# Two interleaved streams through the retention layers, with the weight splitting shared by ScalarE and GpSimd

**Profile.** How to read it: one execution, slowest core, us unless ns; L and a number is a source line. 1 busy time by engine, 2 the same in 40 slices (tenths; PEclk the granted TensorE clock), 3 DMA queues, 4 the chain that set the end, 5 groups by cost and what they waited for, 6 DMA issues and landing times.

```text
span 832.2 us, 10197 instructions
## 1 busy us (share of the span) xinstructions
PE 651.9 (78%) x3652; PEld 522.3 (63%) x3665; DVE 528.7 (64%) x1081; ACT 248.4 (30%) x414; POOL 175.0 (21%) x142
## 2 busy tenths in 40 slices
PE   3778879984899999993649964997795289678985
PEld 3566767563788888882437653775574267456763
DVE  5632636427677867768674476656567954767884
ACT  1422424512332322320222222323332043135432
POOL 7400600064000000008391007006300400270000
PEclk9765979985799999998678566999797789879997
DMA  7272752020013434342020001001200100010001
GB/s 215 65 154 92 188 89 78 3 77 0 3 52 128 123 87 132 101 152 63 1 76 26 2 1 55 9 1 52 76 2 1 51 1 1 4 46 1 1 1 51
DMA packets 44821, 46.99 MB, mean 56 GB/s; under 512 B 6612, under 2 KB 35940, under 8 KB 44648
## 3 DMA queue, kind: packets, MB, share of 16 engines
q1 hardware_dynamic: 44152, 44.80, 19.0%
q0 software_dynamic: 624, 1.61, 0.8%
HBM read 40.94 MB, written 5.32 MB: 56 GB/s over the span
## 4 chain that ended last, share of the span: by engine, by line
PE 21%; DVE 20%; issue 5%; ACT 5%; POOL 1%; ACTq 0%; DVEq 0%; POOLq 0%
PE PS L1254 4%; PE PS L1256 4%; PE PS L1255 4%; PE PS L1632 3%; PE PS L1645 2%; DVE XN L806 2%; DVE nv L825 2%; DVE stats L793 1%; PE PS L1302 1%; DVE QKL L1141 1%; DVE nv L824 1%; DVE WT L1211 1%; PE PS L1260 1%; DVE QKH L1140 1%; ACT QKH L765 1%
## 5 line engine op out<-in xcount | busy, mean ns | idle before, releaser
L1254 PE MATMUL PS<-HH,WFH 128*128 128x512 f32 x244 | 97.4, 399 | 0.0
L1255 PE MATMUL PS<-HL,WFH 128*128 128x512 f32 x244 | 96.2, 394 | 0.0
L1256 PE MATMUL PS<-HH,WFL 128*128 128x512 f32 x244 | 96.0, 394 | 0.0
L413 POOL TENSOR_TENSOR WFH<-RAW,zeros 128x512 fp32r<-128x512 f32 (+2 forms) x22 | 28.6, 1300 | 173.4 <-PE PS L1256 111.0
L1302 PE MATMUL PS<-ident,XN 128*128 128x128 f32 x112 | 22.8, 371 | 49.8 <-DVE XN L806 49.7
L413 POOL TENSOR_TENSOR WAH<-RAW,zeros 128x512 fp32r<-128x512 f32 (+1 forms) x12 | 10.8, 900 | 239.8 <-DMA RAW<-in_L_attn_Wq 177.7
L1254 PE MATMUL PS<-QKH,WFH 128*128 128x512 f32 x96 | 41.7, 434 | 22.1 <-DVE QKL L1141 15.6
L1256 PEld LDWEIGHTS PS<-HH,WFL 128*128 128x128 f32 x244 | 46.6, 191 | 10.0
L1254 PEld LDWEIGHTS PS<-HH,WFH 128*128 128x128 f32 x244 | 46.6, 191 | 9.7
L1255 PEld LDWEIGHTS PS<-HL,WFH 128*128 128x128 f32 x244 | 46.7, 191 | 9.5
L1302 PEld LDWEIGHTS PS<-ident,XN 128*128 128x128 f32 x112 | 19.0, 196 | 53.2 <-issue 38.8
(11 more groups left out here) (254 smaller groups left out, 1696.6 us busy)
## 6 DMA issues: line engine op xcount, KB each, us to landing
RES<-cw_scr SPq DMA_DIRECT2D x32, 256.0 KB, 3.2
RAW<-in_L_ffn_we SPq DMA_DIRECT2D x48, 128.0 KB, 2.2
RAW<-in_L_attn_W SPq DMA_DIRECT2D x16, 256.0 KB, 2.7
QS<-q_scr SPq DMA_DIRECT2D x16, 128.0 KB, 2.8
KS<-k_scr SPq DMA_DIRECT2D x16, 128.0 KB, 3.5
RAW<-in_L_ffn_ws SPq DMA_DIRECT2D x12, 128.0 KB, 5.5
DT<-in_L_wmod POOLq DMA_DIRECT2D x1, 1536.0 KB, 9.6
DT<-in_decay SPq DMA_DIRECT2D x1, 1536.0 KB, 8.0
```

The source lines that it names most:

```text
L413: g.link(pool.tensor_tensor(hi, raw, zeros[:].to_broadcast(raw.shape) if len(raw.shape) == 2 else zeros[:].unsqueeze(2).to_broadcast(raw.s ...
L1254: pe.matmul(dst, wh, xh, start=start, stop=False, skip_group_check=True)
L1255: pe.matmul(dst, wh, xl, start=False, stop=False, skip_group_check=True)
L1256: return pe.matmul(dst, wl, xh, start=False, stop=stop, skip_group_check=True)
```

**Starting point.**

| | before |
|---|---|
| median of 3 runs | 835.92 us (835.42 to 838.0) |
| the profiled execution's own time | 833.96 us |
| its span in the profile | 832.2 us |
| PE (matmul) busy | 651.9 us, 78% |
| DVE busy | 528.7 us, 64% |
| ACT busy | 248.4 us, 30% |
| POOL busy | 175.0 us, 21% |

**Task.**

```python
# h = layernorm(x) * (1 + ca) + sa, then L = 2 layers of:
for i in range(L):
    xn = layer_norm(x, ln_gamma, ln_beta)
    ret = msr(xn, Wq[i], Wk[i], Wv[i], Wg[i], Wo[i], gn_gamma[i], gn_beta[i], D) + x
    rn = layer_norm(ret, ln_gamma, ln_beta)
    ffn = jax.nn.gelu(rn @ W1[i] + b1[i]) @ W2[i] + b2[i]
    x = ffn + ret
# msr: scores = (q k^T) * D (8 heads, no softmax); y = group_norm(scores v); silu(xn @ Wg) * y @ Wo
# then, after a gated residual and a second modulated layernorm:
h = silu(x @ w_gate) * (x @ w_up); out = sparsify_2to4(h) @ w_down
```

**Patch.** The two halves become two streams with tiles, PSUM banks (four each) and semaphores of their own; the lists of TensorE, ScalarE and VectorE for the last expert group, both layers and the MLP are written out, with the work of the two halves interleaved. ScalarE rounds the weights of block 1 and GpSimd forms their rests. GpSimd forms the inverse roots of the layer norms with one add and one power; VectorE's `rsqrt`, left for the group norm, is shorter. ScalarE computes GELU twice, once rounded into `QK1H` and once in full; VectorE only subtracts. The first modulation of block 1 and the centring of Wv move from GpSimd to VectorE. The diff, cut to its core:

```diff
-        QS = sb("QS", [P, 4, 4, S], F32R)
-        KS = sb("KS", [P, 4, 4, S], F32R)
...
+        QKB = sb("QKB", [P, 2, 4, HALF], F32R)
+        ROWT = sb("ROWT", [P, B, 2 * D])
+        HFB = sb("HFB", [P, KC, HALF])
...
-        YT, SQ = (HF[:, c, :].rearrange("p (s t) -> p s t", s=2) for c in range(2))
+        YT, SQ = ([x[:, c, :].rearrange("p (s t) -> p s t", s=2) for x in HFh] for c in range(2))
...
+                sp.wait_ge(*((prep, NU - 1 + n) if i == 0 and n < 2 else (prep1, 14 * i + n - 1)))
...
-                        split(WAH[:, n], WAL[:, n], raw2[n % 2])
...
+            def inverse_root(h):
+
+                seen[h] += 1
+                pool.wait_ge(dve_mv[h], seen[h])
+                g.link(pool.tensor_scalar(pw[:, h], mvh[:, h, :, 1], EPS, None, ALU.add))
+                pool.tensor_tensor(rs[:, h], pw[:, h], pw[:, 2], ALU.pow).then_inc(pool_rs[h], 1)
+
+            def rest_weights(i, n):
+                pool.wait_ge(act_wl, 14 * i + n + 1)
+                raw, whi, wlo = piece_of(i, n)
+                pool.tensor_tensor(wlo, raw, whi.bitcast(F32), ALU.subtract).then_inc(prep1, 1)
+
...
+            rest_weights(0, 4)
+            rest_weights(0, 5)
+            inverse_root(0)
+            inverse_root(0)
+            rest_weights(0, 6)
+            rest_weights(0, 7)
+            inverse_root(1)
...
+            def round_weights(i, n):
+                act.wait_ge(ld_raw[n % 2], 480 + 112 * i + 16 * (n // 2 + 1))
+                if n == 2:
+                    act.wait_ge(dve_cv, i + 1)
+                if i == 0:
+                    act.wait_ge(*((pe_o, 2) if n < 6 else (pe_dn, 2 * NU)))
+                else:
+                    for h in range(2):
+                        act.wait_ge(*{0: (pe_p[h], 2 * i - 1), 1: (pe_p[h], 2 * i), 2: (pe_v1[h], i), 3: (pe_g[h], i)}.get(
+                            n, (pe_y[h], 3 * i - 1) if n < 6 else (f_up[h], 8 * i - 8 + 2 * (n - 6) + 2) if n < 10 else
+                            (f_dn[h], 8 * i - 8 + 2 * (n - 10) + 2)))
+                raw, whi, _ = piece_of(i, n)
+                act.copy(whi, raw).then_inc(act_wl, 1)
+
...
-                    act.activation(SIL[:, s % 2, :], PS[:, 4 + s % 2, :], ACT.Gelu_apprx_tanh, bias=b1[:, i, s % 8:s % 8 + 1]).then_inc(act_up, 1)
...
+            def gelu_hi(i, h, j):
+                act.wait_ge(f_up[h], 8 * i + j + 1)
+                if j >= 4:
+                    act.wait_ge(f_dn[h], 8 * i + j - 3)
+                act.activation(QK1H[h][:, j % 4, :], PS[:, 4 * h + j % 2, :], ACT.Gelu_apprx_tanh, bias=b1[:, i, j:j + 1]).then_inc(f_hh[h], 1)
+
+            def gelu(i, h, j):
+                if j >= 3:
+                    act.wait_ge(f_hu[h], 8 * i + j - 2)
+                act.activation(GL[:, h, j % 3, :], PS[:, 4 * h + j % 2, :], ACT.Gelu_apprx_tanh, bias=b1[:, i, j:j + 1]).then_inc(f_act[h], 1)
...
+            normed_hi(0, 2, 2)
+            gate_hi(0, 1)
+            normed_full(0, 2, 2)
+            round_weights(1, 4)
+            round_weights(1, 5)
+            gelu_hi(0, 0, 0)
+            gelu(0, 0, 0)
+            gelu_hi(0, 0, 1)
...
-            def rsqrt(var, n, y):
-
-                v, i, w, m = (nv[:, k, 0:n] for k in range(4))
-                d.link(dve.tensor_scalar(v, var, EPS, None, ALU.add))
-                d.mark(dve.tensor_scalar(m, v, -0.5, None, ALU.mult))
-                d.link(dve.tensor_scalar(i.bitcast(U32), v.bitcast(U32), 1, None, ALU.logical_shift_right))
-                d.link(dve.tensor_scalar(y.bitcast(I32), i.bitcast(I32), -1, 0x5F3759DF, ALU.mult, ALU.add))
-                for _ in range(3):
-                    d.link(dve.tensor_tensor(w, y, y, ALU.mult))
-                    d.link(dve.tensor_tensor(w, w, m, ALU.mult))
-                    d.link(dve.scalar_tensor_tensor(out=y, in0=w, scalar=1.5, in1=y, op0=ALU.add, op1=ALU.mult))
+            def rsqrt(var, n, y, scale=1.0):
+
+                w, m = (nv[:, k, 0:n] for k in range(2))
+                d.link(dve.tensor_scalar(m, var, -0.5 * scale, -0.5 * EPS, ALU.mult, ALU.add))
+                d.link(dve.tensor_scalar(y.bitcast(I32), m.bitcast(I32), -0.5, float(0x1F05B000), ALU.mult, ALU.add))
+                d.link(dve.tensor_tensor(w, y, y, ALU.mult))
+                d.link(dve.tensor_tensor(w, w, m, ALU.mult))
+                d.link(dve.scalar_tensor_tensor(out=w, in0=w, scalar=1.9622154233, in1=w, op0=ALU.add, op1=ALU.mult))
+                d.link(dve.scalar_tensor_tensor(out=y, in0=w, scalar=1.7301792345, in1=y, op0=ALU.add, op1=ALU.mult))
+                d.link(dve.tensor_tensor(w, y, y, ALU.mult))
...
+            def statistics(src, h):
+
+                for j in range(TH):
+                    d.mark(dve.bn_stats(stats[:, j, :], src[:, TH * h + j, :]))
+                d.settle()
+                for j in range(TH):
+                    ins = dve.bn_aggr(mvh[:, h, j, :], stats[:, j, :])
+                    if j < TH - 1:
+                        d.mark(ins)
+                ins.then_inc(dve_mv[h], 1)
+                taken[h] += 1
+
+            def scaling(src, h):
+
+                dve.wait_ge(pool_rs[h], taken[h])
+                for j in range(TH):
+                    t = TH * h + j
+                    ins = dve.tensor_scalar(XN[:, t, :], src[:, t, :], mvh[:, h, j, 0:1], rs[:, h, j:j + 1], ALU.subtract, ALU.mult)
+                    if j < TH - 1:
+                        d.mark(ins)
+                ins.then_inc(xn[h], 1)
+
...
+            def modulated(h):
+
+                dve.wait_ge(pool_br, 2)
+                dve.wait_ge(pool_rs[h], 1)
+                dve.wait_ge(dve_t, 2 * NU - 2 + 2 * h)
+                for j in range(TH):
+                    t, b = TH * h + j, 2 * h + j // 2
+                    d.mark(dve.scalar_tensor_tensor(out=RES[:, t, :], in0=X[:, t, :], scalar=mvh[:, h, j, 0:1], in1=ROWS[:, b, D:],
+                                                    op0=ALU.subtract, op1=ALU.mult))
+                d.settle()
+                for j in range(TH):
+                    t, b = TH * h + j, 2 * h + j // 2
+                    ins = dve.scalar_tensor_tensor(out=RES[:, t, :], in0=RES[:, t, :], scalar=rs[:, h, j:j + 1], in1=ROWS[:, b, 0:D],
+                                                   op0=ALU.mult, op1=ALU.add)
+                    d.mark(ins)
...
-                    d.link(dve.tensor_copy(QKH[:, s % 4, :], SIL[:, s % 2, :]))
-                    dve.tensor_tensor(QKL[:, s % 4, :], SIL[:, s % 2, :], QKH[:, s % 4, :].bitcast(F32), ALU.subtract).then_inc(dve_hu, 1)
...
+            def hidden1(i, h, j):
+                dve.wait_ge(f_act[h], 8 * i + j + 1)
+                if j >= 4:
+                    dve.wait_ge(f_dn[h], 8 * i + j - 3)
+                dve.tensor_tensor(QK1L[h][:, j % 4, :], GL[:, h, j % 3, :], QK1H[h][:, j % 4, :].bitcast(F32), ALU.subtract).then_inc(f_hu[h], 1)
...
+            project_q_hi(0, 0)
+            project_q_lo(0, 0)
+            project_k(0, 0)
+            project_g(0, 0)
+            project_v1(0, 0)
+            turn1(1, 1, 4)
+            scores1(0, 0, 0)
+            project_q_hi(0, 1)
+            scores1(0, 0, 1)
+            project_q_lo(0, 1)
+            project_k(0, 1)
+            retain(0, 0, 0)
+            scores1(0, 0, 2)
+            turn_retained(0, 0, 0)
+            project_g(0, 1)
+            scores1(0, 0, 3)
+            project_v1(0, 1)
+            retain(0, 0, 1)
+            scores1(0, 0, 4)
+            turn_retained(0, 0, 1)
+            scores1(0, 1, 0)
+            scores1(0, 0, 5)
+            scores1(0, 1, 1)
+            scores1(0, 0, 6)
+            retain(0, 0, 2)
+            retain(0, 1, 0)
+            turn_retained(0, 0, 2)
+            scores1(0, 0, 7)
+            scores1(0, 1, 2)
+            turn_retained(0, 1, 0)
...
+            turn1(0, 2, 2)
+            ffn_first_hi(0, 0)
+            project_o_hi(0, 1)
+            project_o_lo(0, 1)
+            ffn_first_lo(0, 0)
+            ffn_down_hi(0, 0, 0)
+            ffn_up(0, 0, 2)
+            ffn_up(0, 0, 3)
+            ffn_down_lo(0, 0, 0)
+            ffn_down_hi(0, 0, 1)
+            ffn_up(0, 0, 4)
+            ffn_down_lo(0, 0, 1)
+            ffn_down_hi(0, 0, 2)
```

More of the change, by code:

```diff
@@ L495, in _ @@
[L495 to L511, removed]
+            seen = [0, 0]
@@ new lines, in _ @@
+            inverse_root(1)
+            rest_weights(1, 6)
+            rest_weights(1, 7)
+            inverse_root(0)
+            rest_weights(1, 8)
+            rest_weights(1, 9)
+            rest_weights(1, 10)
+            rest_weights(1, 11)
+            rest_weights(1, 12)
+            inverse_root(1)
+            rest_weights(1, 13)
+            rest_mlp(0)
+            rest_mlp(1)
+            inverse_root(0)
+            inverse_root(1)
+            inverse_root(0)
+            rest_mlp(2)
@@ L783, in _ @@
-            for h in range(2):
-                gated_out(1, GB, pe_dn, u0 + 12 + 4 * h, 4 + 2 * NL, h)
```

(401 more changed lines are left out.)

1206 lines of the change are left out of this document (705 added, 501 removed).

**Outcome.** New time over old: 0.8812, so faster.

The kernel takes 736.9 us (median of 4 runs, 734.2 to 739.4) against 835.7 before (median of 4 runs): a ratio of 0.8812, 95% interval 0.8775 to 0.8849.

The account below looks back on a forecast made before the run. TensorE was taken as the bound: 85% of 73.0 us of its waits, 62 us, plus 9 us from a higher clock, 71 us off 835.9, about 765; expected 764 us, between 738 and 795 in 8 cases of 10.

Parts of the forecast that it names:

- TensorE as the bound: Whole changed part: the number of products stays the same, so TensorE remains the bound.
- the waits that would go: TensorE between 400 and 740 us: four groups of waits, 73.0 us, 85% filled by the other half's work, 62 us.
- The clock: Slow score stage at granted clock 0.50: with projections mixed in, 370 matmuls run at the higher clock, giving back 9 us.
- Together 71 us: Sum of 62 us of TensorE waits and 9 us of clock, taken from 835.9 us to about 765.
- What is added lies off that path: Added GELUs (22 us) and roundings (23 us) on ScalarE, a power on GpSimd: claimed to lie off TensorE's path.
- The slower side: ScalarE's fixed order: 34 roundings waiting for GpSimd's buffers hold both streams, 77 us back, about 842 us; slower: chance 0.09.

**Why the prediction was near in the layers and short in its sum.**

**The main cause, as far as the runs show it, is the interleaving of the two halves in the layers: without it this kernel gains nothing there.** With the three lists put back into stage order, and every other part of the change kept, the kernel took 800.5 us instead of 736.9, and the difference lay in the layers: 324.7 us against 261.2, and 326.4 us before the change. With the inverse root back on VectorE and the weight rounding back on GpSimd, but interleaved, the layers took 279.4 us.

How the 65.2 us that the layers gained divide is not shown. The 63.5 us between stage order and interleaved order overstate what interleaving is worth against the old kernel, whose stage order had all PSUM banks for one half at a time, where each stream has half of them: in stage order the two score stages took 108.4 us, against 60.2 us in the kernel before, while the rest of the layers was 49.9 us shorter than before (216.3 against 266.2) without any interleaving. An estimate from these figures, the old score stages and the new rest, gives 277 us for stage order with all banks, and leaves 15 us to the interleaving; no run tried it. And the 47.0 us that stayed with the two moves undone hold the other moves as well, above all the GELU that ScalarE computes twice; no run took that one back.

**TensorE as the bound, and the waits that would go: right in size, not shown in its reason.** The prediction counted four groups of waits, 73.0 us between 400 and 740 us of the span, and expected 85% of them, 62 us, to go because the other half's work would fill them. Between the layers' first and last matmul they were 68.7 us (34.8 + 15.6 + 9.8 + 8.5) and became 7.0 us (0 + 0 + 3.7 + 3.3): 61.7 us. But with everything in stage order again the two largest, for normalised tiles and for the rests of the GELU tiles, stayed at 6.4 and 1.8 us: for these two the other parts of the change were enough, to which the prediction gave no term, so that its total fits so closely is in part luck. What it did not count: other waits, above all for the group norm (7.6 to 13.2 us) and for the rests of q and k (5.1 us, not among the old ones), took some 10 us of it back, so TensorE's idle time in the layers fell by 51.4 us.

**The clock: right in direction, small in size.** It counted 9 us for one score stage of layer 0 that ran at a granted clock of 0.50. It took them from two stretches of 20 us, 99 against 75 ns for a matmul, but the second still held projections up to 608.7 us; over the score stages themselves 333 matmuls were busy for 30.9 us at 0.55 and for 20.0 us at 0.92. The matmuls of the layers were busy for 13.8 us less, at 0.89 instead of 0.82. In stage order the same 1520 matmuls were busy for 261.6 us, interleaved for 227.7 us, with score stages at 0.53 and 0.55 against 0.89 and 0.85. The Trainium skill, "TensorE: Matmul & The Clock Gate", part 1, says that the array's clock has these two levels, 1.2 and 2.4 GHz, and depends on how busy the engine has been recently. The two orders agree with it: TensorE was busy for 70 and 73% of the score stages in stage order and for 90 and 91% interleaved. The kernel before does not rank so: its score stage at 0.55 was busy for 89%, that at 0.92 for 79%. Why one of its two stages ran low is open.

In the layers, then, 71 us were forecast and 65.2 us came.

**The step that failed: "Together 71 us", a sum that stopped at the window's edges.** It took 400 to 740 us for the whole of the change and valued everything else at nothing. Outside the layers the span lost 29.4 us: 19.0 in the experts, 9.1 in the MLP, 1.3 ahead of them. Of the 19.0 us, 4.5 are luck of the two profiled runs: the first 100 matmuls of the experts, which the change does not touch, ran at a clock of 0.85 instead of 0.69. The largest single wait of the rest, 10.8 us for the last hidden tile of the experts, ended at 395 us, just ahead of the window; the way from the experts' first sum to the first transposes of layer 0 fell from 27.6 to 15.4 us.

**The same step in its other half: "What is added lies off that path".** The prediction treated the moves between engines as load to be hidden; that VectorE loses its inverse-root chains it said, but gave it no term in the sum. With the streams in place, undoing the inverse root on GpSimd cost 23.8 us and undoing ScalarE's rounding 14.4 us (in their profiles 4.5 us of each are the first matmuls of the experts again), and undoing both 33.1 us. Both together are worth about 18 us in the layers (279.4 to 261.2), 12 at the end of the experts (199.7 to 187.7), 7.5 in the MLP (95.5 to 88.0): less the 2.7 us by which the part ahead of the experts differed, 35 us of the span. At the ends of the experts and of the second layer a chain is what the next stage waits for: with both moves undone TensorE waited 9.4 us for the first normalised tiles of the layers and 9.6 us for a rest in the MLP, with them 3.0 and 2.2 us.

**The slower side did not happen.** ScalarE's fixed order was to hold both streams behind its roundings, 77 us in the worst case. In the layers its roundings of the feed-forward weights waited 3.5 us for loads, and TensorE's largest wait on ScalarE there was 3.7 us.

What else stays open: with both moves undone the experts still took 7.0 us less than before (199.7 against 206.7). Of these 4.4 us are again their first 100 matmuls (25.4 against 29.8 us); how the rest divides between the new order of the last expert group and the modulation on VectorE no run separated.

**What to carry to other kernels.**

Where TensorE waits at the seams of a stage for one half's chain, a second independent stream can fill the wait and keep the clock up: here 30 us of idle time and 34 us of busy time lie between stage order and interleaved order of the same two streams. But the streams share out the PSUM banks: without the interleaving the score stages took 48 us more than before, about what the rest of the layers had gained. Sum such a change over every stage whose lists it rewrites, the stage ahead and the one behind included, since the seams are where its chains are exposed. Shortening one chain alone may give little: in the old order, 24 us less wait for normalised tiles came with layers only 4.7 us shorter. And compare a stretch that the change does not touch first: here one such stretch differed by 4.5 us between runs.

**What the runs showed of the hardware.**

- A VectorE instruction on 128x4 takes 0.16 us, and often about 1 us when a GpSimd instruction on 128x512 runs beside it; a chain of 13 such steps grew from 2.4 to 7.6 us. With the streams, the old chain and GpSimd's rounding together it took 8.4 us (381.57 to 389.95).
- GpSimd's add and power on 128x4 take 0.22 and 1.03 us at their shortest, 0.32 and 1.12 us on average over twelve: shorter than the VectorE chain even when that runs undisturbed.
- The same 1520 matmuls of the layers were busy for 227.7, 241.6, 254.4 and 261.6 us at granted clocks of 0.89, 0.82, 0.80 and 0.76 in the kernel after, the kernel before, the kernel before with GpSimd's root, and the kernel after in stage order.
- The first 100 matmuls of the experts took 25.1 to 25.4 us in five of the eight profiles and 29.8 us in three (granted clock 0.69), with both times seen for the code of either kernel.
